# In heads 0 to 14 the maximum-pass products are issued ahead of the score products of a slot

### Which function is being tuned?

```python
q = (xn @ q_w + q_b).reshape(B, T, H, dh)      # T = 1024, H = 16, dh = 8
k = (xfn @ k_w + k_b).reshape(B, N, H, dh)     # N = 6404
v = (xfn @ v_w + v_b).reshape(B, N, H, dh)
att = jnp.einsum('bthd,bnhd->btnh', q, k) / np.float32(np.sqrt(dh))
w = jax.nn.softmax(att, axis=2)
y = jnp.einsum('btnh,bnhd->bthd', w, v).reshape(B, T, D)
...
x = x + xattn(_layernorm(x), ctx_768, ...)
x = x + ffn(_layernorm(x), ...)
```

### Which lines change?

`some(slot)`, which issues the maximum-pass units that are due, stands ahead of `scores(par, h, slot)` instead of behind it. `behind(slot)`, the value products, stays third. Nothing else differs; VectorE, ScalarE, GpSimd and the queues have the same programs.

```diff
                 for slot in range(2 * PAIRS):
+                    some(slot)
                     scores(par, h, slot)
-                    some(slot)
                     behind(slot)
                     if slot == PREP_AT and prep_of(h) is not None:
                         prep(h)
```

### What does the profiler show before the change?

How to read it: one execution, slowest core, us unless ns; L and a number is a source line. 1 busy time by engine, 2 the same in 40 slices (tenths; PEclk the granted TensorE clock), 3 DMA queues, 4 the chain that set the end, 5 groups by cost and what they waited for, 6 DMA issues and landing times.

```text
span 1129.1 us, 25303 instructions
## 1 busy us (share of the span) xinstructions
PE 1069.8 (95%) x10329; PEld 358.8 (32%) x10329; DVE 1004.5 (89%) x1113; ACT 951.2 (84%) x1769; POOL 99.6 (9%) x174
## 2 busy tenths in 40 slices
PE   3985999999999999999999999999999999999998
PEld 1541232323232323232222222222222222334466
DVE  7899999999999999999999999999999999203643
ACT  3760899999999999999999999999999999987521
POOL 6760000000000000000000000000000000000232
PEclk9795899999999999999999999999999999999999
DMA  5432005010101010101010201010101010100000
GB/s 166 132 121 63 18 18 110 18 48 18 47 18 47 18 47 18 47 18 47 17 48 17 47 18 47 18 47 18 47 18 43 22 36 1 32 17 1 1 1 19
DMA packets 42999, 43.31 MB, mean 38 GB/s; under 512 B 23099, under 2 KB 35241, under 8 KB 42755
## 3 DMA queue, kind: packets, MB, share of 16 engines
q1 hardware_dynamic: 41931, 41.63, 14.2%
q10 hardware_dynamic: 952, 0.07, 0.1%
HBM read 32.82 MB, written 8.45 MB: 37 GB/s over the span
## 4 chain that ended last, share of the span: by engine, by line
DVE 69%; PE 24%; ACT 4%; issue 3%; DMA 0%; ACTq 0%; DVEq 0%
DVE space L999 67%; PE AC L1369 5%; PE PS L1356 3%; PE PS L1292 3%; PE PS L1591 2%; PE AC L1476 2%; ACT probs L820 1%; PE PS L1616 1%; ACT probs L763 1%; PE PS L1604 1%; PE PS L1462 1%; PE PS L1551 1%; PE PS L1238 1%; PE AC L1246 0%; DVE space L910 0%
## 5 line engine op out<-in xcount | busy, mean ns | idle before, releaser
L999 DVE TENSOR_REDUCE space<-PS 128x2 f32<-128x984 f32 (+1 forms) x832 | 915.2, 1180 | 10.5 <-PE PS L1292 10.1
L763 ACT ACTIVATE probs<-PS 128x512 f32<-128x512 f32 x1500 | 811.2, 596 | 36.6 <-PE PS L1356 26.3
L1369 PE MATMUL AC<-probs,v_head 128*32 128x256 f32 x6000 | 477.0, 391 | 0.0
L1292 PE MATMUL PS<-k_op,q_max 64*128 64x492 bf16 (+1 forms) x1664 | 321.3, 378 | 25.4 <-DVE space L999 25.0
L1356 PE MATMUL PS<-q_exp,k_op 64*128 64x512 bf16 x1500 | 302.0, 388 | 8.3 <-ACT probs L763 8.3
L1369 PEld LDWEIGHTS AC<-probs,v_head 128*32 128x32 f32 x6000 | 119.7, 108 | 260.4 <-issue 142.6
L1356 PEld LDWEIGHTS PS<-q_exp,k_op 64*128 64x128 bf16 x1500 | 75.4, 93 | 316.6 <-ACT probs L763 302.6
L1292 PEld LDWEIGHTS PS<-k_op,q_max 64*128 64x128 bf16 x1664 | 95.3, 109 | 78.0 <-DVE space L999 54.9
L820 ACT ACTIVATE probs<-PS 128x512 f32<-128x512 f32 x100 | 53.1, 603 | 9.8 <-PE PS L1462 9.3
L581 POOL TENSOR_TENSOR mparts_all<-negmax,zero 128x8 bf16<-128x8 f32 x16 | 3.2, 202 | 633.0 <-DVE negmax L1008 633.0
L848 ACT ACTIVATE k_op<-k_op 128x512 f32<-128x512 f32 x16 | 10.0, 628 | 31.7 <-DVE k_op L1173 31.7
(11 more groups left out here) (196 smaller groups left out, 447.6 us busy)
## 6 DMA issues: line engine op xcount, KB each, us to landing
k_op<-k_parts SPq DMA_DIRECT2D x30, 312.0 KB
k_op<-k_parts SPq DMA_DIRECT2D x30, 192.0 KB
k_parts<-space SPq DMA_DIRECT2D x12, 384.0 KB, 2.9
k_op<-k_parts SPq DMA_DIRECT2D x30, 96.0 KB
q_exp<-q_parts SPq DMA_DIRECT2D x34, 56.0 KB
q_parts<-space SPq DMA_DIRECT2D x7, 256.0 KB, 3.1
q_max<-q_parts SPq DMA_DIRECT2D x32, 56.0 KB
space<-in_ctx SPq DMA_DIRECT2D x1, 1632.0 KB, 8.0
```

The source lines that it names most:

```text
L763: s.activation(probs[:, j % PR, hf * HALF:(hf + 1) * HALF], ST[:, ring(h, j, hf) % 3, :], ACT.Exp).then_inc(exp_done, 1)
L999: v.tensor_reduce(blockmax_v[par][:, c, kb, :], MU[:, u % 2 * 2:u % 2 * 2 + 2, 0:w], axis=AX.X, op=ALU.max).then_inc(mx_done, 1)
L1292: ins = p.matmul(MU[:, u % 2 * 2 + g, 0:w], q_max[par][rows, :].rearrange("r (p c) -> r c p", c=TA // 2)[:, c, :], k_op[par][rows, n0:n0 + ...
L1369: ins = p.matmul(AC[32 * q:32 * q + VW, c0:c1], v_head[par][:, j, :], probs[:, j % PR, hf * HALF + c0:hf * HALF + c1], start=(k == 0 and p ...
```

### How long did it take before?

| | before |
|---|---|
| median of 3 runs | 1132.54 us |
| profiled execution, its time | 1130.84 us |
| its span | 1129.1 us |
| TensorE busy | 1069.8 us (95%) |
| VectorE busy | 1004.5 us (89%) |
| ScalarE busy | 951.2 us (84%) |
| GpSimd busy | 99.6 us (9%) |
| VectorE line 999 on the chain that ended last | 67% of the span |

### What happened to the run time?

The kernel now needs 0.54% more time.

| | before | after |
|---|---|---|
| median (6 runs each) | 1132.57 us | 1138.56 us (1137.38 to 1141.72) |
| ratio | | 1.0054, 95% interval 1.0039 to 1.007 |
| profiled execution: time, span | 1130.84, 1129.1 us | 1138.0, 1136.2 us |
| TensorE busy | 1069.8 us | 1082.2 us |
| VectorE busy | 1004.5 us | 1011.6 us |

A forecast was written before the change was run, and what follows sets the result against it. The prediction took VectorE to bound the kernel where the change acts. With the two head-start effects cancelling, only the later last stage remained: 1132.5 + 0.5 = 1133.0 us, range 1129.5 to 1138.0.

The forecast's parts named there:

- the wait at a head's start: Before slot 5's reduction, VectorE waits for a product: 3.2 us in 14 waits of 0.2 us; predicted to stay near 0.2 us.
- VectorE sets the pace where the change acts: Where the change acts, VectorE was taken as the bound: busy 149.19 of 150 us, TensorE 146.48, ScalarE 142.46.
- the change adds no work: In the slots, cyclic order score, maximum, value becomes maximum, score, value; only VectorE's 3.2 us of waiting could be gained.
- The prediction's own way to slower: At 14 head starts, value products still wait, each head keeps 0.46 us: 6.4 us more, 1139.4 us; slower by over 0.2%: 0.28.
- two effects at a head's start: Slots 2 to 5: bank freed 0.46 us later, but path from bank to slot 5's unit 1.3 us, not 1.76; they cancel.
- The last stage: Final stage, where no maximum pass runs: ScalarE was said to enter it about 0.46 us later, the 0.5 us term.

### Why was the prediction wrong?

**The main cause.** The kernel became slower by 6 us (1132.57 to 1138.56) because the weight load that TensorE cannot hide, the first one behind the value products of a slot, is now the strided one of the maximum pass (109 ns) in place of a score load (93 ns), and because TensorE, not VectorE, sets the pace between slots 5 and 25. The slot there went from 1.099 to 1.117 us. Twenty slots times 0.018 us is 0.36 us of the 0.41 us by which each of the first seven heads grew, and the wait at a head's start, (3.8 - 3.2) / 14 = 0.04 us longer, is the rest. The seven heads that also transpose weights in slot 25 stay paced by TensorE behind it and grew by 0.59 us each. Taken away, the cause takes the loss with it: with neighbouring columns as weights the new order measured 1129.72 us beside 1130.82 us for the kernel before, pitch 1.099 us. Added to the old order (score weights strided), it makes the longer slot: pitch 1.116 us, and 1139.12 us beside 1130.82 us, of which about 2 us lie behind the last maximum and are not explained by the slots.

**The step that failed.** The prediction said that VectorE sets the pace where the change acts, being busy for 149.19 of 150 us, that the change adds no work, and that it could therefore act only through the wait of 3.2 us in 14 times. VectorE was as busy after (149.14 of 150 us), though its reductions now came 1.117 us apart in place of 1.099 us. A reduction is recorded with 1.18 us but can start every 1.089 us, so a wait of under 0.09 us is never shown as idle. Before the change the kernel had both paces, 1.089 us from slot 39 to slot 4 of the next head and 1.099 us from slot 7 on, and the starts of the reductions in its trace could have told it. And "no work" was wrong in time: the order decides which weight load is exposed.

**The rivals.** That each score product's own wait for ScalarE costs the time was refuted: with one wait for both, the two loads of a pair ran side by side again (73.2 us of busy load time in place of 149.6), the pitch stayed at 1.118 us, and the kernel was no faster (1138.55 us at best). The prediction's own way to slower gave 1139.4 us, close to the measured time, but by another mechanism: 0.46 us more of VectorE's wait at the start of each of 14 heads, 6.4 us in all. That wait went from 3.2 to 3.8 us in total. The near match of the number is luck and no support for it.

**What held.** The prediction weighed two effects at a head's start, 0.46 us each: ScalarE frees the bank of slot 4's second score product later, and the maximum products of slots 4 and 5 no longer stand behind the scores of their slots. Both came nearly in the size that it gave. The bank was freed, and slot 5's maximum products started, at these times in the kernel after:

```profile
467.00 0.09 PEld L1356 LDWEIGHTS PS<-q_exp,k_op 64*128 64x128 bf16 x1 [0.51 <-ACT probs L763]
...
468.33 0.40 PE L1292 MATMUL PS<-k_op,q_max 64*128 64x492 bf16 x2
```

From the reduction of slot 39 to the freed bank it was 467.00 - 449.88 = 17.12 us in place of 464.84 - 448.17 = 16.67 us, 0.45 us later; from the bank to slot 5's products 1.33 us in place of 1.76, 0.43 us less. With neighbouring columns as weights, where no load is longer, the wait was 2.9 us in total in the new order and 3.0 us in the old. With the new order in slots 0 to 4 alone only the harmful effect is left whole, the waits grew from 3.2 to 6.7 us, and the kernel took 1134.31 us beside 1130.65 us. With it in slots 5 to 25 alone the useful one is left at a head's start, where no wait is shown any more (the remaining 1.9 us, in 7 times, stand behind slot 25), and the kernel took 1134.45 us: the longer slots, less what the wait gave back. The last stage was said to begin 0.46 us later against the last maximum. From the negated maximum of the last head to the end of the span it was 1129.1 - 965.8 = 163.3 us before and 1136.2 - 972.4 = 163.8 us after (rows of that tile, before and then after). This fits, but with the new order in slots 5 to 25 alone, the old one in a head's last slots, it was already 163.7 us, so the cause of the 0.5 us is not shown:

```profile
L1008 DVE TENSOR_REDUCE negmax<-space x16: 258/260/269, 102.9 to 965.8; 128x8 f32<-128x112 f32 x16
```

```profile
L1008 DVE TENSOR_REDUCE negmax<-space x16: 257/259/271, 102.6 to 972.4; 128x8 f32<-128x112 f32 x16
```

The Trainium skill, page "TensorE: Matmul & The Clock Gate", section "Step-by-step: what each phase is for", says that TensorE pulls weight loads ahead of running products where the row groups don't conflict or a background buffer takes them. The traces of the kernels before and after agree for the second pair of a slot, whose loads start within 0.02 us of the first pair's products. The Trainium skill, page "TensorEngine Tiling (Array Packing)", section "Key Properties", says that a change of tiling mode drains TensorE, which would explain why the load behind the value products (128 rows by 32 columns, then 64 rows by 128 columns) is exposed; no run here isolates that.

### What carries over to other kernels?

When products are reordered, ask of every place where a weight load cannot be hidden which load will stand there, and put the cheapest one (neighbouring columns) there. Read which engine sets the pace from the distance between starts of one engine's instructions in each stretch, not from its busy share: an engine whose instructions overlap looks full while it is being fed too slowly. And when an order is changed in one part of a loop only, look at the seam: behind slot 4 the switch itself lengthened the wait by 0.25 us a head in one direction and took away the 0.23 us of it in the other.

### What did the runs show of the hardware?

A weight load of 64 rows by 128 columns in bf16 took 93 ns from neighbouring columns and 108 to 110 ns from every fourth column, by the means of the runs' pages. The difference belongs to the access and not to the place: the maximum pass's load fell to 93 ns when only its columns were changed, and the score load rose to 108 ns when only its own were. Behind a strided load a hidden strided load was recorded with 122 ns. The Trainium skill, page "SBUF — State Buffer", section "Door 1: The DMA port swizzle (why `[64,N]` ≈ `[32,N]`)", tells of lines of 16 bytes within which a stride is free, 8 elements of bf16. Every fourth element of bf16 falls twice in such a line, and here it cost 15 to 17 ns a load; the measurement decides.
